# A graph-attention and expert feed-forward kernel: four neighbouring nodes on one partition, and another order of loads in the opening

**Profiler page.** One profiled execution on the slowest core, in us unless ns is written; L12 is line 12 of the kernel. 1 busy time (PEld: TensorE's weight loads), 2 busy tenths in 40 slices (PEclk: granted clock), 3 DMA queues, 4 the chain that ended last, 5 costly groups with the idle time before them and its releaser, 6 DMA issues. The chain is left out here.

```text
span 369.1 us, 5306 instructions; the slowest of 8 cores (361.6 to 369.1 us)
## 1 busy us (share of the span) xinstructions
PE 312.0 (85%) x1776; PEld 217.7 (59%) x1776; DVE 280.2 (76%) x766; ACT 215.1 (58%) x346; POOL 198.6 (54%) x299
## 2 busy tenths in 40 slices
PE   0255699989989688999979968899897899999996
PEld 0244588637648576764844857676383486354485
DVE  2888598897989988978697998896755957945521
ACT  1295559678475337679555533768834854854742
POOL 1370777288605756749860575677998744700000
PEclk9976699999999889999998988999999999999999
DMA  7899700221110000012311000300150000000101
GB/s 135 265 274 245 245 0 2 77 98 56 57 58 2 0 0 3 0 59 63 110 58 58 2 0 0 115 2 0 59 170 2 1 2 1 1 2 0 57 2 57
DMA packets 12843, 21.54 MB, mean 58 GB/s; under 512 B 1424, under 2 KB 9744, under 8 KB 12688
## 3 DMA queue, kind: packets, MB, share of 16 engines
q1 hardware_dynamic: 12816, 21.21, 19.4%
HBM read 20.15 MB, written 1.05 MB: 57 GB/s over the span
## 5 line engine op out<-in xcount | busy, mean ns | idle before, releaser
L1187 PE MATMUL agg<-X,prob 128*128 128x257 f32 x288 | 75.8, 419 | 4.0 <-ACT prob L937 3.8
L1187 PEld LDWEIGHTS agg<-X,prob 128*128 128x128 f32 x288 | 59.0, 212 | 16.6 <-ACT prob L937 7.5
L1251 PE MATMUL ff<-w2s,prob 128*128 128x256 f16 x576 | 65.0, 273 | 0.6 <-DVE prob L587 0.6
L1251 PEld LDWEIGHTS ff<-w2s,prob 128*128 128x128 f16 x576 | 56.0, 98 | 8.6 <-DVE prob L587 1.5
L324 POOL TENSOR_TENSOR prob<-prob,nbr_t 128x512 f32<-128x512 f32 x40 | 49.3, 1254 | 18.2 <-DVE prob L532 18.2
L1227 PE MATMUL work<-inT,w1s 128*128 128x512 f16 x192 | 47.6, 388 | 10.0 <-DVE prob L587 8.1
L937 ACT ACTIVATE prob<-prob,s 128x512 f32<-128x512 f32 x48 | 33.6, 716 | 30.7 <-POOL prob L324 28.2
L892 ACT ACTIVATE h<-h,shift,rstd 128x256 f32<-128x256 f32 x48 | 27.5, 595 | 40.6 <-DVE shift L456 40.4
L307 POOL TENSOR_TENSOR var_e<-mv,eps_row 128x1 f32<-128x1 f32 (+1 forms) x66 | 16.6, 251 | 57.6 <-DVE mv L572 21.1
L1227 PE MATMUL agg<-inT,w1s 128*128 128x512 f16 x192 | 44.5, 381 | 1.0 <-DVE prob L587 1.0
L308 POOL TENSOR_TENSOR rstd<-var_e,neg_half 128x1 f32<-128x1 f32 (+1 forms) x66 | 38.3, 580 | 5.2
(11 more groups left out here) (138 smaller groups left out, 561.7 us busy)
## 6 DMA issues: line engine op xcount, KB each, us to landing
chunk<-in_w SPq DMA_DIRECT2D x20, 512.0 KB, 3.7
prob<-in_adj SPq DMA_DIRECT2D x8, 512.0 KB, 11.4
row_s<-in_rows SPq DMA_DIRECT2D x1, 1536.0 KB, 21.3
X<-in_x SPq DMA_DIRECT2D x2, 512.0 KB, 7.7
nbr<-in_x SPq DMA_DIRECT2D x1, 1024.0 KB, 5.2
attn_row<-in_attn_rows SPq DMA_DIRECT2D x1, 512.0 KB, 5.5
out<-nbr_t SPq DMA_DIRECT2D x2, 256.0 KB, 2.2
out<-nbr_t SPq DMA_DIRECT2D x4, 128.0 KB, 1.9
```

The source lines that it names most:

```text
L1187: ins = pe.matmul(sum_bank[half][r][:, 0:D + 1], prob[:, 1 - half, t, r * P:(r + 1) * P], X[:, t, :], start=(t == 0 or bool(near) and t == ...
L1251: ins = pe.matmul(ff[r % 2][:, 0:D], hid[:, k, i, r * P:(r + 1) * P], w2s[:, slot, j, k], start=(k == 0 and i + j == 0), stop=(k == KH - 1 ...
```

**Timings so far.**

- time, median of 3 runs: 370.74 us (369.66 to 381.04)
- the profiled execution's own time: 370.89 us
- its span, slowest core: 369.1 us (cores 361.6 to 369.1)
- TensorE busy: 312.0 us (85%)
- VectorE busy: 280.2 us (76%)
- ScalarE busy: 215.1 us (58%)
- GpSimd busy: 198.6 us (54%)
- transfers: 21.54 MB, mean 58 GB/s

**Reference program.**

```python
def core(x, adj):                                     # x (1024, 256), adj (1024, 1024) int32
    x = x + gnn(layernorm(x), adj)                    # layernorm without an affine part
    return x + experts(layernorm(x))

def gnn(x, adj):                                      # 3 layers
    mask = adj + eye(1024) > 0
    for l in range(3):
        si, sj = x @ attn_w[l, :256], x @ attn_w[l, 256:]
        scores = si[:, None] + sj[None, :] + attn_b[l]
        scores = where(scores >= 0, scores, 0.2 * scores)
        attn = softmax(where(mask, scores, -inf), axis=-1)
        h = layernorm(x + attn @ x) * g1[l] + beta1[l]
        ff = gelu(h @ W1[l] + b1[l]) @ W2[l] + b2[l]  # 256 -> 1024 -> 256
        x = layernorm(h + ff) * g2[l] + beta2[l]
    return x

def experts(x):                                       # two experts, 512 nodes each
    n = layernorm(x) * ln_g + ln_b
    xa = n @ attn_w.T + attn_b + x
    y = gelu(xa @ fc1.T + fc1_b) @ fc2.T + fc2_b      # by the expert of the node's half
    return gelu(y @ next_w.T + next_b)
```

**Change tried.** Node 512 * half + 4 * p + q stands on partition p in tile 4 * half + q: x comes in rows of 4 KB, and the adjacency rows are picked to match. Where columns still stand in the order of the nodes, TensorE's transposes and GpSimd's diagonal cut read or write with a stride of four. The raw x lies in a buffer of its own (h's), and GpSimd normalises all eight tiles from there into X. The first attention row comes as one row and is spread over the partitions by a product with ones and a copy by ScalarE; this row, the identity and the bias are issued by ScalarE. The rows of later layers are loaded ahead of the weights. The b2 sums, two weight splits and the score rows stand elsewhere in their engines' lists.

```diff
@@ loads (SyncE)
-            sp.dma_start(X[:, 0:UR, 0:D], rows_of(x, 0, UR)).then_inc(x_loaded[0], 16)
-            sp.dma_start(attn_row[:, 0:1], attn_rows[0:1].partition_broadcast(P)).then_inc(attn_row_in, 16)
-            sp.dma_start(X[:, UR:NT, 0:D], rows_of(x, UR, UR)).then_inc(x_loaded[1], 16)
-            sp.dma_start(ident[:], eye).then_inc(attn_in, 16)
-            sp.dma_start(attn_bias[:], attn_b.partition_broadcast(P)).then_inc(attn_in, 16)
+        def half_rows(tensor, half):
+            return tensor[half * U:(half + 1) * U, :].rearrange("(p q) d -> p q d", q=UR)
+
+        def tile_cols(row, t):
+            half, q = divmod(t, UR)
+            return row[:, half * U:(half + 1) * U].rearrange("p (x q) -> p q x", q=UR)[:, q]
...
+            sp.dma_start(x_raw[:, 0:UR], half_rows(x, 0)).then_inc(x_loaded[0], 16)
+            sp.dma_start(x_raw[:, UR:NT], half_rows(x, 1)).then_inc(x_loaded[1], 16)
             for t in range(NT):
-                sp.dma_start(adj_in[:, (t + UR) % NT], adj[t * P:(t + 1) * P, :]).then_inc(adj_loaded[t], 16)
-            for dst, src in ((h[:, 0:L], b2_rows.partition_broadcast(P)), (row_s[:], rows.partition_broadcast(P))):
+                half, q = divmod(t, UR)
+                sp.dma_start(adj_in[:, (t + UR) % NT], half_rows(adj, half)[:, q]).then_inc(adj_loaded[t], 16)
+            for dst, src in ((b2_rows_in, b2_rows.partition_broadcast(P)), (row_s[:], rows.partition_broadcast(P))):
                 sp.dma_start(dst, src).then_inc(rows_in, 16)
+            sp.dma_start(attn_row[:, 1:L], attn_rows[1:L].partition_broadcast(P)).then_inc(later_rows_in, 16)
...
@@ GpSimd
-                own = nbr[:, it, it * P:(it + 1) * P]
+                own = tile_cols(nbr[:, it], it)
...
-            pool.wait_ge(cols_ready, 1)
-            for t in range(UR):
-                pool.tensor_scalar(X[:, t, 0:D], X[:, t, 0:D], mv[:, 0, t, 0:1], rstd[:, 0, t:t + 1], ALU.subtract, ALU.mult)\
-                    .then_inc(xn_ready[0], 1)
-            for it in range(UR, UR + 2):
-                own_edge(it)
-
-            pool.wait_ge(rows_in, 2 * 16)
-            for i in range(L):
-                ins = pool.tensor_tensor(row_s[:, i, 1], row_s[:, i, 1], h[:, i], ALU.add)
-            ins.then_inc(b2_added, 1)
-            own_edge(UR + 2)
+            pool.wait_ge(rstd_ready[START], HALVES)
+            for t in range(NT):
+                pool.tensor_scalar(X[:, t, 0:D], x_raw[:, t], mv[:, 0, t, 0:1], rstd[:, 0, t:t + 1], ALU.subtract, ALU.mult)\
+                    .then_inc(xn_ready[t // UR], 1)
+                if t in (UR - 1, UR + 2, NT - 1):
+                    own_edge((UR, UR + 1, UR + 2)[(UR - 1, UR + 2, NT - 1).index(t)])
...
                 if l == 0:
-                    pool.wait_ge(b2_added, 1)
+                    pool.wait_ge(rows_in, 2 * 16)
+                    for i in range(L):
+                        step(pool.tensor_tensor(row_s[:, i, 1], row_s[:, i, 1], b2_rows_in[:, i], ALU.add))
                 for r in range(UR):
                     add_b2(A, r)
...
@@ VectorE
                     start_dots(0, UR, NT)
-                    scores(A, 0)
                     need(step(start_scores(0, UR, NT)))
                     columns(0, 1)
-                    for t in range(1, NT):
+                    scores(A, 0)
+                    scores(A, 1)
+                    for t in range(2, NT):
                         scores(A, t)
-                        if t <= UR:
-                            normalise(UR + t - 1)
-                            for it in (UR + (t - 1) // 2 * 2, UR + (t - 1) // 2 * 2 + 1):
-                                row_max(l, (t - 1) % 2, it)
-                        if t == UR:
+                        if t < UR + 2:
+                            for it in (UR + (t - 2) // 2 * 2, UR + (t - 2) // 2 * 2 + 1):
+                                row_max(l, t % 2, it)
+                        if t == UR + 1:
                             guard(B)
+                    score_rows(0)
+                    score_rows(1)
...
                     first_shift(A, r)
                 if l == 0:
-                    score_rows(0)
+                    split_low(next(chunks))
+                    split_low(next(chunks))
                 first_sums(B, (0, 1))
-                if l + 1 < L:
+                if 0 < l < L - 1:
                     split_low(next(chunks))
                 first_shift(B, 0)
                 first_shift(B, 1)
-                if l == 0:
-                    split_low(next(chunks))
                 for d in range(KD):
                     turned_low(A, d)
                 first_sums(B, (2, 3))
-                if l == 0:
-                    score_rows(1)
...
@@ ScalarE
+            act.dma_start(first_row[:], attn_rows[0:1].rearrange("l w d -> l (w d)")).then_inc(first_row_in, 16)
+            act.dma_start(ident[:], eye).then_inc(ident_in, 16)
+            act.dma_start(attn_bias[:], attn_b.partition_broadcast(P)).then_inc(bias_in, 16)
...
+            act.activation(attn_row[:, 0].rearrange("p w d -> p (w d)"), h_bank[:, 0:2 * D], ACT.Copy).then_inc(attn_row_ready, 1)
             for it in range(UR):
                 neighbours(it)
             for it in range(UR):
                 neighbours_turned(it)
-            for it in range(2):
-                neighbours(UR + it)
-            for half in range(HALVES):
-                copy_s(0, half)
+            neighbours(UR)
+            copy_s(0, 0)
...
@@ TensorE
-                    ins = pe.transpose(bank[:, t * P:(t + 1) * P], nbr[:, it, t * P:(t + 1) * P], ident16[:])
+                    ins = pe.transpose(bank[:, t * P:(t + 1) * P], tile_cols(nbr[:, it], t), ident16[:])
...
-                    ins = pe.transpose(s_bank[half][:, r * P:(r + 1) * P], s_ij[:, t, 1:2].to_broadcast([P, P]), ident[:])
+                    ins = pe.transpose(tile_cols(s_bank[half][:, 0:U], r), s_ij[:, t, 1:2].to_broadcast([P, P]), ident[:])
...
-                        ins = pe.transpose(agg[d + 2 * (which == 1)][:, r * P:(r + 1) * P], src[:, d * P:(d + 1) * P], ident[:])
+                        dst = agg[d + 2 * (which == 1)][:, 0:U].rearrange("p (x q) -> p q x", q=UR)[:, r]
+                        ins = pe.transpose(dst, src[:, d * P:(d + 1) * P], ident[:])
...
+            pe.matmul(h_bank[:, 0:2 * D], ones[:], first_row[:], start=True, stop=True).then_inc(first_row_spread, 1)
...
-                    if t == (UR - 1, NT - 3, NT - 3)[l]:
+                    if t == (NT - 3, NT - 3, NT - 3)[l]:
                         broadcast(B)
```

More of the change, by code:

```diff
@@ L117, in adj_ffn_kernel @@
         far_col = sb("far_col", [P, 1])
+        tick_in = sb("tick_in", [P, 1])
+        ones = sb("ones", [1, P])
+        first_row = sb("first_row", [1, 2 * D])
         prob_words = prob[:, :, :, :].rearrange("p a t u -> p (a t u)")
@@ L126, in adj_ffn_kernel @@
         H_row = hT_rest
+        x_raw = h
+        b2_rows_in = near_sum[:, 0:L, 0:D]
         x_in, z2 = nbr_words[:, 0], nbr_words[:, 1]
@@ L150, in adj_ffn_kernel @@
         adj_loaded = [sem(f"adj_loaded{i}") for i in range(NT)]
-        attn_in = sem("attn_in")
-        attn_row_in = sem("attn_row_in")
+        ident_in = sem("ident_in")
+        bias_in = sem("bias_in")
+        first_row_in = sem("first_row_in")
+        first_row_spread = sem("first_row_spread")
+        attn_row_ready = sem("attn_row_ready")
         rows_in = sem("rows_in")
+        later_rows_in = sem("later_rows_in")
         consts_in = sem("consts_in")
@@ L162, in adj_ffn_kernel @@
         cols_scaled = sem("cols_scaled")
-        b2_added = sem("b2_added")
         nbr_made = sem("nbr_made")
@@ L244, in adj_ffn_kernel @@
         next_bank = ((agg[2], agg[3]), (agg[0], agg[1]))
-        def rows_of(tensor, t0, n):
-            return tensor[t0 * P:(t0 + n) * P, :].rearrange("(t p) d -> p t d", p=P)
+        def half_rows(tensor, half):
[3 more added lines that the diff above has]
+            return row[:, half * U:(half + 1) * U].rearrange("p (x q) -> p q x", q=UR)[:, q]
         @block.sync
@@ L275, in _ @@
             for dst, src in ((bias1s[:], bias1), (norm_col[:], norm_cols), (ffn_col[:], ffn_cols), (out_col[:], out_cols),
-                             (attn_row[:, 1:L], attn_rows[1:L].partition_broadcast(P)),
                              (attn_ws[:], attn_w.rearrange("(k p) n -> p k n", p=P)),
@@ L283, in _ @@
             sp.wait_ge(guard_ready, GNN)
-            sp.dma_start(x_in, rows_of(x, 0, NT)).then_inc(xin_loaded, 16)
+            for half in range(HALVES):
+                sp.dma_start(x_in[:, half * UR:(half + 1) * UR], half_rows(x, half)).then_inc(xin_loaded, 16)
             for c in range((STAGES - 1) * CHUNKS, STAGES * CHUNKS):
@@ L348, in _ @@
             power(START, 0, UR, 1)
-            pool.wait_ge(attn_in, 2 * 16)
+            pool.wait_ge(ident_in, 16)
             pool.tensor_copy(ident16[:], ident[:]).then_inc(ident_ready, 1)
@@ L380, in _ @@
```

(66 more changed lines are left out.)

**After the run.** The edit saved 1.1% of the run time.

The change made the kernel faster, by less than half of what was forecast: the ratio of the times is 0.989 (95% interval 0.984 to 0.994), about 4 us where 9 were forecast, with runs of 367.94 and 364.72 us against 369.66 to 371.05 us before. (The median of all four runs, 372.86 us, holds two in which one die ran slower, and isn't compared, like the run of 381.04 us before.) In the traced execution the spans of the cores are 359.4 to 366.1 us; before they were 361.6 to 369.1 us.

A forecast was written before the change was run, and what follows sets the result against it. TensorE was taken as the limit from about 45 us, the opening as held by GpSimd's wait; 9.4 us from an earlier mask, about 1 lost, perhaps 0.75 returned, made about 9 us less: 361.5 us, range 356.5 to 367.

The forecast's parts named there:

- the 9 us: Whole kernel: the forecast's sum of all terms, about 9 us less, for a time of 361.5 us.
- The mask 9.4 us earlier: Opening, GpSimd: without the wait, normalisation ends near 28.3 us and layer 0's mask comes near 29.6 us, not 38.98.
- the term of 4.5 us: Opening loads: 4 KB rows and no broadcast bring x and adjacency tiles about 4.5 us earlier; normalisation starts near 17.5 us.
- One microsecond lost by the second half's scores: Layer 0's aggregation: the second half's broadcast is asked for later, TensorE has less lead, about 1 us lost.
- way to end slower: Strided transposes and stores at half speed, and VectorE waiting for rows past 45 us: about 374 us; slower 0.05.
- The b2 sums in GpSimd's slack: Ahead of add_b2: three sums of 2.08 us stand where GpSimd has slack from the feed-forward products; no cost counted.
- The split's 0.75 us: Ahead of the first hidden product: earlier VectorE weight splits may return the 0.75 us that TensorE waits.
- Strided transposes: TensorE's transposes: permuted strides cost little, most of them in idle time.
- the belief that the gain runs through to the end: From about 45 us TensorE is the limit, so an earlier start of layer 0's aggregation should carry to the end.

**Why the prediction was right in its direction and wrong in its size.**

**The main cause.** The kernel got faster because GpSimd no longer waits for the broadcast weight rows in the middle of the opening. Moved alone in the kernel before, this wait and its b2 sums give a ratio of 0.990, the whole change 0.989; with the wait put back the changed kernel takes 1.005 times the time of before. So the layout with four nodes on a partition, the attention row spread by TensorE and the other moves brought nothing on balance.

**Where the 9 us went.** The forecast was 9.4 us from an earlier mask, 1 us lost by the second half's scores, 0.75 us won by earlier weight splits, and nothing for the b2 sums. On the mean of the eight cores the trace has 6.0 us at the second block (the products behind that mask) and 1.1 us in the rest of the first half; then 2.4 us lost on the second half's first products, 1.2 won up to the first hidden product, 0.6 lost from there to the first feed-forward sums, 1.8 lost behind the b2 sums, and 0.8 lost in the later layers: 2.7 us are left. Three steps of the forecast failed: the gain was read off one core, the loss of the second half's scores was put too low, and the b2 sums were put at nothing.

**The mask 9.4 us earlier: right on the core that was read, not on all.** The forecast let the eight normalisations start at 17.5 us and the first mask at 29.6 us. They came at 17.47 and 29.75 us, and TensorE's second block 9.2 us earlier, at 31.72 us instead of 40.94. The estimate of 4.5 us from earlier loads held too (normalisation at 17.47 us, not 21.94). But the profiled core was one of four late ones: its loads ran at 133 GB/s in the first 10 us, the early four's already at 189 to 194, and these four began the normalisation at 16.8 to 17.5 us before the change and at 17.4 to 18.1 after it. For them the term of 4.5 us was nothing. On the mean of the eight cores the second block moved from 38.0 to 32.0 us, 6.0 us. On the slow core, which set the time, 9 us was the right start for the sum; its end moved by 6.2 us (365.7 to 359.5 us for its last product). But another core became the slowest, one on which the second block came 4.3 us earlier and the last product 1.7 us later.

**One microsecond lost by the second half's scores: mis-sized.** The forecast put this loss at 1 us. The stretch of the second half's first two row tiles, up to the second two, grew by 2.4 us on the mean, from 7.0 to 9.4 us. The forecast's reason was the late broadcast of the second half's bounds; that alone isn't it, since with the broadcast 3.6 us earlier the stretch was still 9.2 us. VectorE's score rows (work on the attention rows of later layers, not needed before layer 1), which the change puts ahead of these scores, took 4.5 us there on core 3. With the broadcast early and the score rows back behind the aggregation the stretch was 6.95 us on every core; the score rows back with the broadcast left late was not tried. The forecast named a wait of VectorE for these rows as a part of its way to end slower, but had the work itself nowhere in its sum: the rows had landed, and the work ran from 39.67 to 44.12 us, at first while GpSimd masked.

**The b2 sums in GpSimd's slack: wrong.** This is the step that the forecast put at nothing: 2.08 us of GpSimd's work, moved in front of add_b2 (the scaling of the normed rows and the adding of b2), where the engine was said to have time to spare. There they took 3.02 us, and GpSimd then ran without a pause to 87.2 us; in the kernel before, its list had a gap of only 1.25 us in that place. Behind them the scores of layer 1 came late, TensorE waited 1.83 us where it had waited 0.73 us, and on four of eight cores the granted clock fell after it. With the sums moved between the masks of the two halves the wait was 0.74 us, no core lost its clock there, and the stretch from the first feed-forward sums to layer 1's first broadcast was 26.4 us on every core, as before the change, where the changed kernel had 27.4 us at best and 29.2 at worst. That is 1.8 us on the mean. With the wait and the sums put back into the opening this stretch was 26.4 us as well.

Core 0 of the changed kernel shows the price of that fall, first in its timeline of TensorE, then in the windows around it (the granted clock is the third number from the end):

```profile
98.94 0.32 PE L1142 MATMUL agg<-ident,s_ij 128*128 128x128 f32 x1 [1.83 <-DVE s_ij L629]
99.94 2.74 PE L1233 MATMUL work<-inT,w1s 128*128 128x512 f16 x6 [0.68 <-DVE prob L585]
```

```profile
96.00:100.00 4.00, 1.49 (x9) 0.74 (x8) 3.44 (x16) 2.33 (x5) 1.93 (x4) 0.93 0.00 1
100.00:104.00 4.00, 4.00 (x13) 1.48 (x14) 2.29 (x4) 1.18 (x2) 0.00 (x0) 0.64 0.34 95
```

The six products behind the two waits take 2.74 us; on core 3 of the same execution the same six take 1.47 us. The window shows the granted clock at 0.64: a part of it was spent at 1.2 GHz, not 2.4. The Trainium skill, TensorE: Matmul & The Clock Gate, section What's actually happening, says that a monitor sets this clock by how busy TensorE has been; the trace agrees, since the fall comes behind the waits, though the same waits brought none on core 3.

**The split's 0.75 us: won, and half of it lost again.** From the second half's second two row tiles to the first hidden product the mean went from 9.1 to 7.8 us. But from there to the first sums it went from 13.9 to 14.5 us; on core 3 TensorE now waits 0.71 and 0.21 us for the hidden products' input.

**Strided transposes: right.** The forecast expected them to cost little; at half speed they were a part of its way to end slower. The eight turns of one adjacency tile took 0.61 us at the full clock before (44.24 us) and take 0.61 us now (33.55 us), so the permuted reads cost nothing that shows. Turns that write with a stride cost no more either: eight float32 turns in the last stage took 1.04 us before (329.08 us) and after (322.89 us).

**Both losses undone.** With the broadcast early, the score rows behind the aggregation and the b2 sums between the masks, the mean end is 354.9 us, 6.5 us below the kernel before, as much as the second block gained (6.0 us), and the ratio is 0.981. So besides the reading of one core, what failed was the belief that the gain runs through to the end: it was paid out to two engines, VectorE and GpSimd, whose work the change had put in the way. Whether the new layout and loads earn anything once these losses are gone stays open: the kernel before with the wait moved and the sums between the masks was not run.

What stays open, too: cores lose their granted clock at different places, and why one of them does and another, with the same wait, does not was not settled.

**What to carry to other kernels.**

A wait in an in-order list costs all that stands behind it, and moving it was worth as much here as the whole rewrite; but the work that stood behind the wait has to go somewhere, and each new place needs its own look: is the engine idle in that stretch, and what stands behind it. When a front stage gets shorter, follow the gain from stage to stage through the trace, on all cores, and not on the slowest core alone: here that core was 9.2 us earlier at the second block, the mean 6.0. A repair can look nearly worthless alone while another loss sits behind it: the early broadcast with the score rows moved back won 1.4 us at the first sums and 0.7 us at layer 1's first broadcast; with the b2 sums out of the way as well it was 3.6 us there.

**What was not expected of the hardware.**

**Neighbouring cores got their first loads at different times.** In the kernel before one core of each pair (0 and 1, 2 and 3, 4 and 5, 6 and 7) converted its first adjacency tile at 10.9 to 11.5 us and the other at 15.3 to 16.0 us. In the kernel with only the wait moved, with the same loads, it was again one of each pair, partly the other one (10.7 to 11.6, and 15.1 to 15.9 us). With the changed loads all eight were at 9.5 to 10.9 us, and at 9.3 to 11.7 us in the five further kernels with these loads. So the change evens out the start of the cores; what of it does so (4 KB rows, or no broadcast between the halves of x) was not tried. The Trainium skill, DMA: Bandwidth & Descriptors, section Bandwidth, says that two cores of one HBM domain that both stream get about half its bandwidth each; that would fit these pairs, though no run here shows which cores share a domain, and the shares weren't even: in the first 10 us of the kernel before one core of each pair moved 189 to 194 GB/s, the other 129 to 136.

**VectorE and GpSimd slow each other.** The changed kernel's VectorE, core 3, in the middle of the first half:

```profile
39.67 1.00 DVE L449 CUSTOM_DVE_ANT_0 junk<-row_s,attn_row 128x256 bf16<-128x256 f32 x1
...
40.60 1.37 DVE L449 CUSTOM_DVE_ANT_0 junk<-row_s,attn_row 128x256 bf16<-128x256 f32 x1
...
41.90 0.41 DVE L449 CUSTOM_DVE_ANT_0 junk<-row_s,attn_row 128x256 bf16<-128x256 f32 x1
```

The same product of two 128x256 rows took 1.00 and 1.37 us while GpSimd masked (39.24 to 41.69 us), and 0.41 us after. In the kernel before, where GpSimd stood idle beside them, all four such products took 0.42 us on every core. In the same way the third of GpSimd's b2 sums took 1.50 us and the product behind them 1.74 us (at 73.07 us), both while VectorE split weights; the first two sums took 0.73 and 0.64 us and most of the later products 0.72 us. The Trainium skill, GPSIMD Engine Reference, section Specifications, says that GpSimd shares its SBUF interfaces with VectorE, with contention for VectorE's instructions that have two SBUF inputs; the trace agrees, and gives the size: up to 3.3 times.
